# Two choices per row counted up and down from an expert's origin, and placed batch by batch

**Profile.** One profiled execution on the slowest core, in us unless ns is written; L12 is line 12 of the kernel. 1 busy time (PEld: TensorE's weight loads), 2 busy tenths in 40 slices (PEclk: granted clock), 3 DMA queues, 4 the chain that ended last, 5 costly groups with the idle time before them and its releaser, 6 DMA issues. The chain is left out here.

```text
span 1649.2 us, 21506 instructions
## 1 busy us (share of the span) xinstructions
PE 1350.8 (82%) x7462; PEld 765.3 (46%) x7462; DVE 1241.1 (75%) x1956; ACT 980.7 (59%) x1842; POOL 619.2 (38%) x638
## 2 busy tenths in 40 slices
PE   5798889888888888888899999999999776108970
PEld 4122222222222222222489888888989566106750
DVE  5887888788888888887679789789776345607964
ACT  2147888787887888787765555555555452304652
POOL 4423002310041002224356546556655222562562
PEclk8569999999999999999999999999999777558995
DMA  3110111121111312000000000000000300114116
GB/s 112 53 37 20 59 42 43 40 86 47 48 48 46 99 60 60 21 1 2 1 0 1 1 1 1 1 1 1 1 1 1 106 13 18 36 51 132 41 42 156
DMA packets 65710, 63.01 MB, mean 38 GB/s; under 512 B 8578, under 2 KB 57186, under 8 KB 65218
## 3 DMA queue, kind: packets, MB, share of 16 engines
q1 hardware_dynamic: 60177, 51.74, 10.9%
q0 software_dynamic: 4096, 8.92, 1.6%
q10 hardware_dynamic: 1329, 0.98, 0.2%
HBM read 35.01 MB, written 26.21 MB: 37 GB/s over the span
## 5 line engine op out<-in xcount | busy, mean ns | idle before, releaser
L496 DVE TENSOR_REDUCE row_max<-psum 128x1 f32<-128x1024 f32 x512 | 603.2, 1219 | 108.3 <-PE psum L489 96.9
L789 ACT ACTIVATE prob<-psum 128x512 f32<-128x512 f32 x1024 | 532.5, 610 | 148.8 <-PE psum L1119 148.4
L489 PE MATMUL psum<-k_ops,q_ops 48*128 48x512 bf16 x1024 | 350.8, 405 | 12.5 <-DVE row_max L496 9.4
L1119 PE MATMUL psum<-q_ops,k_ops 51*128 51x512 bf16 x1024 | 305.2, 386 | 48.7 <-ACT prob L789 32.9
L113 POOL TENSOR_TENSOR act_low<-acts,act_high 128x512 fp32r<-128x512 f32 (+1 forms) x200 | 260.9, 1305 | 202.4 <-ACT act_high L1392 202.3
L1150 PE MATMUL psum<-prob,v_ops 128*32 128x512 f32 x2048 | 273.6, 606 | 23.3 <-ACT oT L753 22.6
L1119 PEld LDWEIGHTS psum<-q_ops,k_ops 51*128 51x128 bf16 x1024 | 74.8, 94 | 369.4 <-ACT prob L789 269.6
L1386 ACT ACTIVATE gated<-psum 128x512 f32<-128x512 f32 (+1 forms) x200 | 119.4, 597 | 170.2 <-PE psum L109 168.7
L1473 DVE TENSOR_TENSOR prod<-gated,psum 128x512 f32<-128x512 f32 x176 | 120.7, 686 | 71.9 <-PE psum L109 41.4
L1392 ACT ACTIVATE act_high<-acts 128x512 fp32r<-128x512 f32 (+1 forms) x200 | 125.0, 625 | 36.2 <-DVE acts L1476 35.7
L1476 DVE TENSOR_TENSOR acts<-prod,psum 128x512 f32<-128x512 f32 x176 | 120.9, 687 | 6.1
(11 more groups left out here) (350 smaller groups left out, 2237.5 us busy)
## 6 DMA issues: line engine op xcount, KB each, us to landing
slots<-zeros SPq DMA_DIRECT2D x8, 576.0 KB, 5.0
slots_raw<-slots SPq DMA_DIRECT2D x8, 576.0 KB, 7.8
choice_outs<-zeros SPq DMA_DIRECT2D x8, 512.0 KB, 7.6
expert_raw<-in_w_dram SPq DMA_DIRECT2D x16, 256.0 KB, 5.7
got<-choice_outs SPq DMA_DIRECT2D x8, 512.0 KB, 7.2
k_ops<-k_parts SPq DMA_DIRECT2D x31, 96.0 KB
q_ops<-q_parts SPq DMA_DIRECT2D x31, 96.0 KB
q_parts<-partq SPq DMA_DIRECT2D x18, 128.0 KB
```

The costliest lines, as they stand in the source:

```text
L489: last = pe.matmul(wide_bank(m)[:, c, :], q_ops[u % BUFFERS][rows, p, n * P:(n + 1) * P], k_ops[u % BUFFERS][rows, p, c * BANK:(c + 1) * B ...
L496: dve.tensor_reduce(rows[:, column(i):column(i) + 1], wide_bank(m).rearrange("p a n -> p (a n)"), axis=AX, op=ALU.max).then_inc(S["a_freed ...
L789: act.activation(prob[k % PROBS][:, h, :], ps[:, score_bank(use), :], ACT.Exp).then_inc(S["a_exp"], 1)
L1119: pe.matmul(ps[:, score_bank(use), :], k_ops[u % BUFFERS][rows, p, n * P:(n + 1) * P], q_ops[u % BUFFERS][rows, p, c * BANK:(c + 1) * BANK ...
```

**Starting point.**

| what | value |
|---|---|
| time, median of 3 runs | 1650.15 us |
| the profiled execution's own time | 1651.03 us |
| its span | 1649.2 us |
| TensorE matmuls, busy | 1350.8 us (82%) |
| VectorE, busy | 1241.1 us (75%) |
| ScalarE, busy | 980.7 us (59%) |
| GpSimd, busy | 619.2 us (38%) |
| from 1440 to 1480 us: TensorE, VectorE, GpSimd busy | 0.00, 3.69, 28.95 us |

**Task.**

```python
x = x + ga * _L1_attn_ref(h, Wq, Wk, Wv, Wo, decay_logit, out_scale)
h = _layernorm(x, axis=-1) * (1 + cb) + sb
logits = xt @ wg
scores = jax.nn.softmax(logits, axis=-1)
gates_k, idx_k = jax.lax.top_k(scores, K)
gates_k = gates_k / jnp.sum(gates_k, axis=-1, keepdims=True)
masks = jax.nn.one_hot(idx_k, E, dtype=jnp.int32)
m = jnp.transpose(masks, (1, 0, 2)).reshape(K * T, E)
locs_full = jnp.cumsum(m, axis=0) - 1
loc = jnp.sum(locs_full * m, axis=-1)
loc = loc.reshape(K, T).T
valid = (loc < cap).astype(xt.dtype)
disp = disp.at[idx_k.reshape(-1), loc_c.reshape(-1)].add(contrib)
h = jax.nn.relu(jnp.einsum('ecd,edh->ech', disp, w1) + b1[:, None, :])
out = jnp.einsum('ech,ehd->ecd', h, w2) + b2[:, None, :]
y = jnp.einsum('tk,tkd->td', gates_k * valid, out[idx_k, loc_c])
```

**Patch.** Each expert gets an area of 2 x 1024 + 2 rows in DRAM, with an origin in the middle: first choices are numbered downward from it and second choices upward, so that neither needs the other's total. Both are chosen, counted (the product on TensorE also adds up earlier tiles and batches) and placed in each batch, and all 16 tiles of a batch are sent then. The expert stage reads a window of 1024 rows whose first row is computed from the total of first choices and loaded into registers; which choice a row belongs to follows from its place in the window. The separate stage after the attention is gone. The order in the attention is new: the first batch's normalized and turned rows are made during the last batch of the stage before, the products of the next batch come ahead, the next outputs follow the first counts, and the product with the decay to the end moves from GpSimd to VectorE.

```diff
-        slots_dram = nc.dram_tensor("slots", [SLOTS + K * TOKENS, ROW], F32, kind="Internal").ap()
...
+        AREA = 2 * ROOM + 2
+        slots_dram = nc.dram_tensor("slots", [E1 * AREA, ROW], F32, kind="Internal").ap()
+
+        outs_dram = nc.dram_tensor("choice_outs", [K * TOKENS + 2 * SLOTS, P], F32, kind="Internal").ap()
...
+                            for above in range(2):
+                                first = e * AREA + 1 + above * ROOM
+                                other(slots_dram[first:first + ROOM].rearrange("(n p) d -> p n d", p=P), zeros[:])
...
-                                       scale=mod_cols[:, 0, b, 4:5]).then_inc(S["f_hT"], 1)
+                        add, times = (mod_cols[:, 0, b, 3:4], mod_cols[:, 0, b, 4:5]) if b < B else \
+                            (mod_cols[:, 1, 0, 0:1], mod_cols[:, 1, 0, 1:2])
+                        act.activation(hT[:, c * BANK:(c + 1) * BANK], bank7, ACT.Identity, bias=add, scale=times) \
+                            .then_inc(S["f_hT"], 1)
...
+                        if b + 1 == B:
+                            for c in range(2):
+                                if at == FIRST_ROWS_AT[c]:
+                                    turned_rows(B, c)
...
+                        dve.wait_ge(S["f_xT"], 2 * (B - 1))
+                        for n in range(NT):
+                            if n % 2 == 0:
+                                yield
+                            dve.tensor_scalar(xn[:, n, :], x_all[:, n, :], mv1[0][:, n, 0:1], root1[0][:, 6, n:n + 1],
+                                              ALU.subtract, ALU.mult).then_inc(S["f_xn"], 1)
...
-                def put(ch, n, chosen, earlier, totals, columns, targets):
...
-                    for e in range(E1):
-                        ch.did(ch.eng.tensor_tensor_scan(through[:, 0:n, e], scan_ones[:, 0:n], totals[:, :, e], 0.0,
-                                                         ALU.mult, ALU.add))
...
+                choice = small("choice", B, K, E1, NT, dt=BF16)
+                fresh = small("fresh", K * E1 * NT)
+                through = [small(f"through{i}", K, E1, NT, dt=BF16) for i in range(2)]
+                taken = small("taken", B + 1, K, E1, dt=BF16)
+                ahead1, place = [small(n, K, E1, NT) for n in ("ahead1", "place")]
+                slot = small("slot", K, TILES)
...
+                in_turn = [("qT", 0), ("turned1", 0), ("vals", 0), ("near", 0), ("pairs", 0), ("xT1", 1)]
...
+                    in_turn += [("xT2", b - 1), ("logits", b - 1), ("turned2", b - 1), ("first", b - 1)] if b else []
...
+                    in_turn += [(w, b + 1) for w in ("qT", "turned1", "vals", "near", "pairs")] if b + 1 < B else []
...
+                        sp.wait_ge(S["l_window"], 1)
+                        for e in range(E1):
+                            window_first.append(sp.value_load(window_u[0:1, e:e + 1], min_val=e * AREA + 1, max_val=e * AREA + 1 + ROOM))
...
+                            out = flat(what, b)[:, 0:NT * E1].rearrange("p (e n) -> p e n", n=NT)
+                            pe.matmul(out, own_tile[:, k, :], choice[:, b, k], start=True, stop=False)
+                            last = pe.matmul(out, up_to[:, k, :], through[b % 2][:, k], start=False, stop=not b)
+                            if b:
+                                last = pe.matmul(out, up_to[:, k, :], taken[:, b, k].unsqueeze(2).to_broadcast([P, E1, NT]),
+                                                 start=False, stop=True)
+                            last.then_inc(S["l_counts" if k else "l_first_counts"], 1)
 
...
+                        for b in range(B):
                             if b + 1 < B:
-                                copies(b + 1)
-                            if b < B:
-                                act.wait_ge(S["l_var2"], b + 1)
-                                root_of(1, b)
+                                qT_copy(b + 1)
+                                start_rows(b + 1)
+                            deviation(b)
+                            if b + 1 < B:
+                                vals_copy(b + 1)
+                            second_rows(b)
                             if b + 2 < B:
-                                normed(0, b + 2)
                                 hT1_of(b + 2)
+                            hT2_of(b)
+                            rows_copy(b)
...
+                            for k in range(K):
+                                chosen = choice[:, b, k].rearrange("p e n -> p n e")
+                                choose(others[:] if k else logit[:, now, :], best[:, k, now], chosen)
+                                done = S["l_chosen" if k else "l_first_chosen"]
+                                whole = lambda ap: ap.rearrange("p e n -> p (e n)")
+                                dve.tensor_tensor_scan(whole(through[b % 2][:, k]), fresh[:, 0:E1 * NT], whole(choice[:, b, k]), 0.0,
+                                                       ALU.mult, ALU.add).then_inc(done, 1)
+                                dve.wait_ge(done, b + 1)
+                                if k == 0:
+                                    link(dve.scalar_tensor_tensor(others[:], chosen, -1e30, logit[:, now, :], ALU.mult, ALU.add))
+                            total = tt(taken[:, b + 1], taken[:, b], through[b % 2][:, :, :, NT - 1], ALU.add)
+                            if b + 1 < B:
+                                link(total)
+                            else:
+                                total.then_inc(S["l_chosen"], 1)
...
+                        def places(k, b):
+
+                            what = "counts" if k else "first"
+                            counted, kept, placed = [S[n] for n in (("l_counts", "l_counts_sb", "l_placed") if k else
+                                                                    ("l_first_counts", "l_first_sb", "l_first_placed"))]
+                            dve.wait_ge(counted, b + 1)
+                            ts(ahead1[:, k].rearrange("p e n -> p (e n)"), flat(what, b)[:, 0:NT * E1], float(ROOM), float(-ROOM),
+                               ALU.min, ALU.max).then_inc(kept, 1)
+                            dve.wait_ge(kept, b + 1)
+                            link(tt(place[:, k], ahead1[:, k], origin[:, k].unsqueeze(2).to_broadcast([P, E1, NT]), ALU.add))
+                            link(tt(place[:, k], place[:, k], choice[:, b, k], ALU.mult))
+                            link(dve.tensor_reduce(slot[:, k, tiles_of(b)], place[:, k].rearrange("p e n -> p n e"), axis=AX, op=ALU.add))
+                            dve.tensor_copy(to_slot[:, k, tiles_of(b)], slot[:, k, tiles_of(b)]).then_inc(placed, 1)
...
+                        for_outputs(0)
+                        last_norm()
+                        for b in range(B):
                             if b:
-                                choose_first(b - 1)
-                            if b < B:
-                                dve.wait_ge(S["l_y"], b + 1)
-                                dst = x_all[:, tiles_of(b), :]
-                                tt(dst, dst, tiled("y", b), ALU.add).then_inc(S["l_added"], 1)
-                                dve.wait_ge(S["l_added"], b + 1)
-                                all_of(norm1_stats(dve, ch, 1, b * NT, NT))
-                                norm1_variance(dve, 1, b * NT, NT).then_inc(S["l_var2"], 1)
+                                places(0, b - 1)
+                            outputs(b)
                             if b:
-                                counts_kept(b - 1)
-                                if b < B:
-                                    place_first(ch, b - 1).then_inc(S["l_placed"], 1)
-                            if b < B:
-                                dve.wait_ge(S["l_std2"], b + 1)
-                                inverse_of(1, b).then_inc(S["l_norm2"], 1)
+                                places(1, b - 1)
+                            variance2(b)
+                            inverse2(b)
+                            if b + 1 < B:
+                                for_outputs(b + 1)
+                            if b == 0:
+                                dve.wait_ge(S["l_setup"], 1)
+                            choices(b)
+                        for k in range(K):
...
-                        place_first(ch, B - 1).then_inc(S["t_first"], 1)
...
-                        put(ch, TILES, choice[:, 1], in_tile(0), in_tile(1), slice(TILES, CHOICES), to_slot[:]) \
-                            .then_inc(S["t_placed"], 1)
...
-                        dve.wait_ge(rows_sent, 16 * last)
...
-                        pool.wait_ge(S["t_placed"], 1)
-                        for n in range(TILES):
-                            if n % ((B - 1) * NT) == 0:
-                                pool.wait_ge(S["t_numbers"], 1 + n // ((B - 1) * NT))
-                            send(pool, to_slot, n)
...
```

(132 more changed lines are left out.)

312 lines of the change are left out of this document (99 added, 213 removed).

**Outcome.** Run time went down by 3.0%.

The changed kernel takes 1600.16 us, median of 4 runs (1598.14 to 1603.06), against 1650.35 us (1649.28 to 1651.22) for the kernel before. The ratio is 0.9698, with a 95% interval of 0.9681 to 0.9714. The prediction was 1606 us, 1596 to 1616.

The account below looks back on a forecast made before the run. The queue of sends was taken to bound the stretch after the second attention; logits at 1405 + 6 + 24 + 5.5 put the read at 1440.5 against 1483.0, 42 less, 44 with smaller savings: 1606 us, 8 in 10 between 1596 and 1616.

Parts of the forecast that it names:

- The queue fits into a batch: Attention loop: 16 second-choice sends per batch need about 20 us and fit, as batches follow every 26.3 us.
- The way to a slower kernel: VectorE beside every send: all 64 cost 1.97 + 0.30 us, read at 1489, 1656 us; slower given 0.02.
- The start of the stage: Attention stage begins with first transposed rows ready, about 4 us earlier; the shared-expert stage pays about 2.
- The period: Batch loop of the attention: period falls from 26.3 us to about 24, counted as 3 x 2.5.
- -3.1 for placement: Loop, between addition to x_all and norm: 4.4 us of placement leave, shorter placements of an estimated 1.3 return.
- +2.3 for the wait on the first choice: Loop: the next outputs now wait for the first choice, about 2.3 us, ten operations of about 0.2.
- -1.4 for ScalarE: Loop: ScalarE's norm for a later batch no longer stands in front, perhaps 1.4 us.
- The stretch behind the loop: Last addition to last logits: no gain counted; last logits put near 1414.5 - 2 - 3 x 2.5 = 1405.
- The tail: After the last batch's sends: the read follows 5.5 us later, as before the change.
- The sum: Read of the slots: 1405 + 6 + 24 + 5.5 = 1440.5 against 1483.0, 42 less; with further savings 44.
- a stage and a table load less: Beyond the 42 us: one phase and its table load less, and placement partly overlapping sends, leave 44.
- The main term, the sends: After the second attention: only the last batch's 16 second-choice sends can remain behind its logits; last 16 sends add 22 to 25 us.

**Why the prediction was right, and where its terms were off.**

**The main cause.** The gain of 50.2 us comes first of all from 24 sends that no longer wait for the end of the last batch. Before the change GpSimd sent 32 tiles of second choices, one every 1.26 us where nothing slowed them and 43.7 us in all, while TensorE had nothing to do. With only the second choices sent after all first ones again, the kernel took 1631.62 us instead of 1600.16, and the stretch from the last logits to the last send grew by 30.3 us, which is 24 x 1.26. In the changed kernel that stretch is 33.3 us shorter than before. By the traces 2.2 of the other 3 us are an earlier start: the last batch's first send follows the logits after 6.4 us instead of 8.6, with no barrier and no stage between them. The rest is a gap of 0.5 us that stood ahead of the second choices, and 0.4 us less in slowed sends.

**The queue fits into a batch: right.** The forecast was 20 us of sends in a period of about 24. Measured were 23.8 to 24.0 us, with GpSimd idle for 3.7 to 4.7 us ahead of the first send of each batch from the second on. That is not a wide margin: in the variant that makes the first rows in the attention stage again, two periods took 22.2 us at a granted clock of 0.85, and ahead of one batch the idle time was 0.75 us. The way to a slower kernel, sends slowed by VectorE throughout, did not come. Nearly all sends took 0.95 to 0.97 us beside VectorE's work. Three of the last 16 took 1.97 us and one 1.35 us, beside VectorE's split of the expert weights; without the split all took 0.96 us, which gave 3.4 us back. The Trainium skill, "SBUF — State Buffer", section "SBUF: two separate sides", says that VectorE and GpSimd share a port pair as an exclusive lock: a VectorE operation with two SBUF inputs, against a GpSimd operation that reads SBUF, or the GpSimd operation itself gets it for the whole instruction, whichever starts first. The traces agree as far as they go: the split has two SBUF inputs, and the sends that began inside it were slow. The product with the decay has two as well (1.2 to 1.3 us): sends that began with it or before it took 0.96 us, and two that began 0.67 and 0.91 us into it, in two variants of the kernel, took 1.38 and 1.14 us. That a port is the cause was not tested by itself.

**The start of the stage: the mis-sized term.** The prediction gave the early first rows 4 us and charged 2 us for them in the stage before, net 2. The first addition to x_all came 10.9 us earlier. With the first rows made in the attention stage again, it came 7.9 us later within the stage; another 2.5 us are the order, in which ScalarE and TensorE go straight to the first products; and 0.5 us an earlier begin of the stage. The charge was too small to measure: the stage before took 477.6 us instead of 477.2, and the same stage varied from 475.6 to 478.4 us in other runs. With this alone corrected, the forecast of 1606 us falls by 8.9 us to about 1597.

**The period: right on average.** The forecast had each period shrink by 2.5 us; the pieces that it named, -3.1 for placement, +2.3 for the wait on the first choice and -1.4 for ScalarE, add up to -2.2. The three periods fell by 0.9, 2.6 and 3.8 us, together by 7.3, from 79.0 to 71.7. In the second period the pieces are -4.9 (addition to the end of the norm's steps), -1.4 (ScalarE free at once), +0.8 (its rows to the logits) and +2.9 (logits to the next addition). So placement was worth more than forecast, and ScalarE's part less. These pieces are read from two traces; no run changed one of them alone. The mean granted clock of TensorE over the three periods was 0.78 before and 0.79 after, so it made little of this gain. Computing the outputs ahead of the first counts did not win the last piece back: the one period that can be compared at a like clock grew from 22.2 to 23.0 us, as VectorE still placed first and added afterwards.

**The stretch behind the loop: a gain put at nothing.** From the last addition to the last logits the forecast took nothing off. This stretch fell by 3.1 us, from 19.8 to 16.6. By the traces that is placement, which left it too: VectorE closes the norm 5.1 us after the addition instead of 8.3. The forecast had read its 4.4 us of placement in this very stretch, but took them off the three periods alone.

**The tail: the price of a drain was missed.** The prediction took 5.5 us from the end of the last send to the read, from before the change. It became 8.0 us, 2.5 more. GpSimd drains its queue at a stage's end, and that took 5.28 us behind 64 sends, where the removed stage had 40 sends behind its drain and took 3.31 us. That is 2.0 of the 2.5 us; another 0.35 are a longer clearing of semaphores behind it (0.44 us instead of 0.09). With a drain after each of the first three batches, the last one had 16 sends behind it and took 1.35 us, and the read came 3.9 us earlier behind the last send. The address in a register, the first suspect, is not the reason: with constants in its place the read came 0.17 us earlier only. From the read to the first product it took a further 0.9 us longer, 5.1 instead of 4.1; this was still 0.8 us with constants, and 0.1 to 0.5 us in the five other variants of the changed kernel. Its cause stays open.

**The sum: misses of both signs.** The forecast had the read at 1440.5 us, and it came at 1430.8. The start gave 8.9 us more than forecast and the stretch behind the loop 3.1, and the tail took 2.5 back. From the read on it went the other way: the forecast granted another 1.5 us for a stage and a table load less and for placement beside sends, and the changed kernel took 1.1 us longer there. So 51.1 us were gained between the two traces (50.2 in the medians) where 44 were forecast. The main term, the sends, was right by its mechanism; that the total came within 6 us is in part luck.

**What to carry to other kernels.**

When a serial queue drains with every other engine idle, look for what makes its items wait for a total; here two counts that run in opposite directions from one origin took the total away, and the queue went into slack that the loop already had. Measure how much of each period the queue may fill before adding to it. When a piece of work leaves a loop, take it off the part behind the last full period as well. Compare the pieces of a loop at a like granted clock, and read effects of a few microseconds in the trace: one run with constants in place of registers gave the forecast time for a reason that its trace refuted.

**What the runs showed of the hardware.**

- At a stage's end, with all sends landed, GpSimd's drain took about 0.083 us for each indirect send since the drain before: 1.35 us for 16, 3.31 us for 40 and 5.28 us for 64, though the first of the 64 had begun 97 us before. Drains between batches, reached with sends still in the queue, ended 2.0 to 3.6 us after the last of their 16 sends; the spread is not explained.
- The third period, with the same work on TensorE, took 23.8, 22.2 and 20.6 us at a mean granted clock of 0.78, 0.85 and 0.92, the last with 8 sends in it instead of 16 (the levels are 1.2 and 2.4 GHz, so a mean tells how the window is split between them). Kernels with like work ahead of the loop had different shares, within one trace too. What decides it wasn't tried. The Trainium skill, "TensorE: Matmul & The Clock Gate", section "What's actually happening", describes a gate with these two levels, set by how busy TensorE has been. The two levels agree with the means seen here, which all lie between them.
